# Order of value projection, scores and key copies in a four-layer windowed-attention kernel

## The diff under test

TensorE makes the scores of pairs 2 and 3 ahead of the values of the next quad, where it made them behind. VectorE adds the bias of pair 2 ahead of the value copy, and takes the maximum of pair 2 behind it. ScalarE makes the second of the three key copies in slot 1, behind the query copy, where it stood in slot 2 behind the exponential of pair 1 and the copy of pair 0's transposed weights (12 heads only).

```diff
 # ScalarE
                             act.activation(QT[:, o, :, :].rearrange("p j n -> p (j n)"),
                                            queries_at(l, i), ACT.Copy,
                                            scale=float(C // nh) ** -0.5).then_inc(a_qe, 1)
+                            if nh == 12:
+                                key_slot(1)
                         if s == 2 and on(0):
                             rise(i, 1)
                             turned(i, 0)
                         if s == 2 and nh == 12 and on(1):
-                            key_slot(1)
                             key_slot(2).then_inc(a_ke, 1)
 # TensorE
                         if s == 1 and on(0):
                             turn_pair(i, 0)
+                        if s == 2 and on(0):
+                            wait(a_bi, i.pair(1))
+                            score((2, 3))
                         if s == 2 and on(1):
                             wait(a_qe, i + 1)
 ...
                             last.then_inc(a_v, 1)
                         if s == 2 and on(0):
-                            wait(a_bi, i.pair(1))
-                            score((2, 3))
                             turn_pair(i, 1)
 # VectorE
-                    def bias_and_max(s):
+                    def add_bias(s):
 ...
                         dve.tensor_tensor(dst, scores_of(nh, s), b.rearrange("p (g n) -> p g n", g=4),
                                           ALU.add).then_inc(a_bi, 1)
+
+                    def find_max(s):
+                        u = i.pair(s)
                         wait(a_bi, u)
                         dve.reduce_max(mx[:, s, 0:nh], S[:, s, 0:n].rearrange("p (h k) -> p h k", k=N),
                                        axis=AX.X).then_inc(a_mx, 1)
+
+                    def bias_and_max(s):
+                        add_bias(s)
+                        find_max(s)
 ...
+                        if s == 2 and on(0):
+                            add_bias(2)
                         if s == 2 and on(1):
                             wait(a_v, i + 1)
 ...
                             dve.tensor_copy(dense, made).then_inc(a_vd, 1)
                         if s == 2 and on(0):
-                            bias_and_max(2)
+                            find_max(2)
                         if s == 3 and on(0):
                             bias_and_max(3)
```

## The computation

```python
xn = norm(x)                                  # over the image (layer 0) or the token
xw = windows(roll(xn, (-3, -3)))              # (B*64, 49, 96)
q, k, v = split_heads(xw @ qkv_w + qkv_b)
attn = (q * scale) @ k.T + bias + mask        # mask is an input in layer 0
attn = softmax(attn)                          # over 49 keys
out = (attn @ v) @ proj_w + proj_b
x = x + roll(unwindows(out), (3, 3))
h = gelu(norm(x) @ w1 + b1)                   # layer 3 norms h once more
x = x + h @ w2 + b2
```

## The kernel as it stood

| what | value |
|---|---|
| median of 3 runs | 7762.99 us (7760.24 to 7762.99) |
| profiled execution, own time | 7769.24 us |
| its span | 7767.2 us |
| PE busy | 7330.6 us, 94% |
| DVE busy | 6106.5 us, 79% |
| ACT busy | 4892.0 us, 63% |
| POOL busy | 5306.4 us, 68% |
| granted TensorE clock | 0.991 |
| two key copies, L800, one after the other | 1.06 us |
| bias addition, L1337, 12 heads | 0.77 us |
| value copy, L1382 | 0.56 us |

### Profiler output for the unedited kernel

One profiled execution on the slowest core, in us unless ns is written; L12 is line 12 of the kernel. 1 busy time (PEld: TensorE's weight loads), 2 busy tenths in 40 slices (PEclk: granted clock), 3 DMA queues, 4 the chain that ended last, 5 costly groups with the idle time before them and its releaser, 6 DMA issues.

```text
span 7767.2 us, 310302 instructions
## 1 busy us (share of the span) xinstructions
PE 7330.6 (94%) x109682; PEld 5706.9 (73%) x109682; DVE 6106.5 (79%) x18129; ACT 4892.0 (63%) x8745; POOL 5306.4 (68%) x6567
## 2 busy tenths in 40 slices
PE   7999999999899999999989999999998999999999
PEld 5777777777677777777767777777776777777777
DVE  7868778778786877867878687786787878778677
ACT  5747657467674755746767475674677747567467
POOL 6947657577894766757788475674778857567577
PEclk9999999999999999999999999999999999999999
DMA  2101101010110110101012011010101201011010
GB/s 69 40 6 34 46 18 33 6 43 10 31 46 23 34 44 20 33 5 45 7 34 61 8 34 41 24 33 6 45 3 37 58 11 33 13 27 31 10 43 25
DMA packets 310200, 227.63 MB, mean 29 GB/s; under 512 B 217471, under 2 KB 305858, under 8 KB 306730
## 3 DMA queue, kind: packets, MB, share of 16 engines
q1 hardware_dynamic: 308098, 216.88, 10.5%
q10 hardware_dynamic: 1670, 5.22, 0.2%
HBM read 117.62 MB, written 104.37 MB: 29 GB/s over the span
## 4 chain that ended last, share of the span: by engine, by line
POOL 35%; issue 26%; PE 23%; DVE 7%; POOLq 4%; DVEq 2%; ACT 1%; ACTq 0%
POOL S L683 17%; PE ps L1111 8%; PE ps L1084 8%; POOL G L673 7%; POOL xn L699 4%; POOL rstd L655 4%; DVE xn L1298 2%; DVE bst L1137 2%; PE ps L1098 2%; DVE x L1460 1%; PE ps L929 1%; DVEq L1298 1%; PE ps L961 1%; POOL mv L726 1%; DVE agg L1145 1%
## 5 line engine op out<-in xcount | busy, mean ns | idle before, releaser
L683 POOL TENSOR_TENSOR S<-S,mx 113x588 f32<-113x588 f32 (+1 forms) x2048 | 2057.3, 1008 | 901.1 <-DVE mx L1340 885.5
L806 ACT ACTIVATE S<-S 113x588 f32<-113x588 f32 (+1 forms) x2048 | 1246.3, 609 | 832.8 <-POOL S L683 817.4
L988 PE MATMUL ps<-turn,S 113*123 113x113 f32 (+2 forms) x8704 | 1331.0, 278 | 102.6 <-ACT PT L811 73.5
L1340 DVE TENSOR_REDUCE mx<-S 113x12 f32<-113x588 f32 (+1 forms) x2048 | 1359.6, 664 | 70.7
L811 ACT ACTIVATE PT<-ps 123x490 f32<-123x490 f32 (+1 forms) x2048 | 1049.1, 512 | 458.2 <-PE ps L988 440.3
L988 PEld LDWEIGHTS ps<-turn,S 113*123 113x123 f32 (+2 forms) x8704 | 925.7, 167 | 515.8 <-ACT PT L811 328.6
L1084 PEld LDWEIGHTS ps<-w,G 128*98 128x98 f32 x12288 | 1152.4, 168 | 159.5 <-issue 87.0
L1084 PE MATMUL ps<-w,G 128*98 128x96 f32 (+1 forms) x12288 | 1153.5, 250 | 0.0
L1111 PE MATMUL ps<-h,w 97*128 97x392 f32 x3072 | 1124.7, 503 | 9.1 <-ACT G L894 9.1
L1337 DVE TENSOR_TENSOR S<-ps,bias 113x588 f32<-113x588 f32 (+1 forms) x1536 | 964.9, 628 | 182.2 <-PE ps L977 130.7
L961 PEld LDWEIGHTS ps<-Va,PT 123*49 123x49 f32 (+1 forms) x18432 | 756.2, 125 | 327.0 <-ACT PT L811 256.9
(11 more groups left out here) (106 smaller groups left out, 12175.6 us busy)
## 6 DMA issues: line engine op xcount, KB each, us to landing
v_between<-Vd SPq DMA_DIRECT2D x384, 165.4 KB
Va<-v_between SPq DMA_DIRECT2D x768, 41.3 KB
Vb<-v_between SPq DMA_DIRECT2D x768, 27.6 KB
v_between<-Vd SPq DMA_DIRECT2D x128, 153.1 KB
Vl<-v_between SPq DMA_DIRECT2D x256, 76.6 KB
out_dram<-x SPq DMA_DIRECT2D x15, 1176.0 KB
x<-x_dram SPq DMA_DIRECT2D x14, 1176.0 KB
mask<-mask_dram SPq DMA_DIRECT2D x258, 37.5 KB
```

The lines of the kernel that those rows point to most:

```text
L683: pool.tensor_tensor(v, v, m, ALU.subtract).then_inc(a_sub, 1)
L806: act.activation(S[:, p, 0:nh * N], S[:, p, 0:nh * N], ACT.Exp).then_inc(a_exp, 1)
L988: last = pe.transpose(ps[0:rows, PT_BANK, PAIR * b:PAIR * b + TOK], S[:, p, at:at + rows], turn[:, :])
L1340: dve.reduce_max(mx[:, s, 0:nh], S[:, s, 0:n].rearrange("p (h k) -> p h k", k=N), axis=AX.X).then_inc(a_mx, 1)
```

## A guess before measuring

No engine alone was taken to bound a quad: TensorE and VectorE, both nearly full, hand each other work. From 7763 us, minus 19, minus 20, plus 19 gave 7743; small ScalarE gains made it 7740 us, range 7700 to 7785.

## On the chip

About level: a run takes 0.22% less time than it did.

| | before | after |
|---|---|---|
| median of 12 runs | 7763.42 us (7758.24 to 7776.86) | 7748.79 us (7739.08 to 7755.46) |
| ratio, with its 95% interval | | 0.9978 (0.9971 to 0.9986) |
| profiled execution, own time and span | 7769.24 us, 7767.2 us | 7740.19 us, 7738.1 us |
| layer 0, one steady quad of attention | 10.49 us | 10.20 us |
| layer 1 | 10.26 us | 10.18 us |

What follows compares the result with a forecast made beforehand.

Steps and rivals of the forecast that it cites:

- The key copy fits ScalarE's gap and frees the key bank in layer 0.: 12-head layers: second key copy, about 0.53 us, fits ScalarE's gap (0.99 us in layer 0), freeing the bank 0.5 us sooner.
- Half of that wait counts in layer 0, 0.15 us a quad, 19 us.: Layer 0: input transposes waited 0.29 us for the key copy; half counted, GpSimd being nearly full: 19 us saved.
- The value copy's wait of 0.44 us becomes a wait for the scores: VectorE, layers 1 and 2: addition fills the wait, pair 2's maximum comes 0.06 to 0.1 us sooner, 20 us saved.
- Layer 3's output transposes slip by 0.3 us and half counts: 19 us.: Layer 3: late value copy delays output transposes about 0.3 us; half counted, a GpSimd loop spanning two quads: 19 us lost.
- The opposite way: Late value copy costs 38 us in 12-head layers, 38 in layer 3; key bank nothing: 7819 us; slower given 0.24.
- small gains: Elsewhere on ScalarE: small gains taking the likeliest case from 7743 to 7740 us.

## Afterwards

### Why the prediction was right on the whole, and where it failed

Main cause: the kernel is 14.6 us faster (7748.79 for 7763.42 us, ratio 0.9978, 0.9971 to 0.9986) because gains in the 12-head layers stand against a loss in layer 3 of more than half their size. In steady quads layer 0 gains 37 us, most of it because the earlier key copy frees the key bank for TensorE's input transposes, and layers 1 and 2 gain up to 22 us together; layer 3 loses 36 us, because the scores ahead of the values make the value copy late and the output transposes wait for the bank that it frees. With the values ahead of the scores again in layer 3 alone, the kernel took 7714.29 us, 49 us less than the kernel before: the loss is real and is that layer's.

- **The key copy fits ScalarE's gap and frees the key bank in layer 0.** Right. Made alone, it brought the kernel to 7740.06 us and layer 0 from 10.49 to 10.26 us a quad, and the transposes' wait of 0.29 us was gone. With everything else changed and this copy left in its old place, the kernel took 7776.68 us, slower than before.
- **Half of that wait counts in layer 0, 0.15 us a quad, 19 us.** This term failed. The key copy alone gave 0.23 us a quad, 0.8 of the wait, and both moves 0.29 us, 37 us in all; the order alone gave layer 0 another 0.07 us, which the prediction had not counted there. GpSimd's being nearly full was taken as a brake, but its subtractions still waited for VectorE's maxima: over 140 us of layer 0 for 6.4 us before, 4.2 us with the key copy alone and 3.9 us after, some 0.2 us less a quad. The traces show that it had that room; no run tested GpSimd by itself.
- **The value copy's wait of 0.44 us becomes a wait for the scores, leaving about 0.08 us a quad in layers 1 and 2, 20 us.** The size was near: 0.095 us in layer 2, and in layer 1 0.077 us in the changed kernel, but only 0.03 to 0.06 us in four others with the same first three layers; 16 to 22 us in all. The reason failed. The wait of 0.44 us did become one of 0.38 us, and the maximum of pair 2 did come sooner, by 0.13 us; but it did so without the earlier key copy too, and then layers 1 and 2 gained 0.00 and 0.03 us. The traces show the input transposes later in that kernel (3.50 us after the query copy in layer 2, for 3.27 before and 3.25 with both moves). The key copy alone gave 0.02 and 0.00. The key bank matters in these layers too, once the order has changed, and the sum had given it nothing there.
- **Layer 3's output transposes slip by 0.3 us and half counts: 19 us.** The mechanism was right, the size was missed by 17 us, as much as layer 0's: 0.285 us a quad, 36 us. The transposes slipped by 0.51 us (2.41 to 2.92 us after the query copy), and the next quad's scores with them: its first maximum starts 4.89 us after the query copy before and 5.37 us after. The value copy started 0.56 us later rather than 0.47, and the transposes started 0.15 us behind its end, which the sum had left out. Of the slip 0.56 counted (0.285 of 0.51), and in the kernel with a shorter copy 0.6 (0.125 of 0.21), so "half counts" was near. Where the half comes from shows in the single quads: they took 6.83 and 7.28 us in turn before, 7.07 and 7.28 us with the shorter copy and 7.37 and 7.28 us after, so one of two took the whole slip and the other nothing. That the loop of two quads closes through GpSimd was not shown.
- **The opposite way, in which the late copy holds the transposes in the 12-head layers too (38 us lost there, 38 us in layer 3, nothing from the key bank, 7819 us or, by half, about 7785 us).** The slip is there, the cost is not: in layer 2 they start 3.76 us after the query copy, for 3.63 before and 3.59 with the key copy alone, yet layers 1 and 2 gained. Its 38 us for layer 3 was nearer than the 19 us of the forecast; what it missed is that layer 0 gained 37 us, which it had put at nothing. Its own last figure is loose: half of its two losses beside the 20 us saved make 7781 us, and half of its whole excess 7791 us, for the 7785 us given.

That layer 3's loss comes from TensorE's order is shown by three more runs. With VectorE's order put back in that layer alone (value copy ahead of the addition), it stayed at 7.34 us a quad. With the copy cut from 384 to 96 columns, layer 3 fell to 7.17 us under the new order and stayed at 7.05 under the old: the copy is on the path only where the values come last. The late values are also sent on later by their transfer, but no engine waited for a transfer in 140 us of layer 3, before or after. The values, the transposed outputs and the projection share one bank. The Trainium skill (PSUM — Partial Sum Buffer, "PSUM bank collisions raise a hardware error") asks for guards by bank and 32-partition quadrant rather than by address; by that rule other columns of the bank would not have spared the wait. No run here shows a collision.

The misses nearly cancel, and that is luck: 18 us too little for layer 0 stand against 17 us too little for layer 3's loss. The terms were 19 and 20 us saved, 19 us lost and some 3 us of small gains, 23 us in sum; measured in steady quads it was 37 and 22 saved, 36 lost, 23 in sum. The medians show 15 us. The two traces themselves lie 29 us apart, 24 of them in the attention loops and 5 outside, so the rest is no place in them that the terms left out: the twelve executions of the kernel before differ by up to 19 us (7758.24 to 7776.86), and layer 1's gain by 6 us from kernel to kernel. What differs from one execution to the next was not traced. What also stays open is the exact loop that holds layers 1 and 2 near 10.24 us under either move alone: the waits are read from the traces, and no run took one of them away by itself.

### What to carry to other kernels

Where one change touches stages of different shape, price each apart, by the distance between like instructions in the steady loop, and try it in each stage alone: here a switch for one layer turned 0.2% into 0.6%. Moving work ahead on the engine that feeds two consumers made the second consumer late here by the whole moved piece and more (the value copy by 0.56 us for scores of 0.47 us in layer 3, by 0.85 us for 0.75 us in layer 2), so follow that consumer to whoever waits for the buffer it frees, and add the hand-over behind its end to the slip. Then ask which of two bundled moves earns the gain: one may be worth more alone, and in another stage neither may be worth anything without its partner.

### What the runs showed of the hardware

VectorE's copies out of the matmul banks took 0.56 us for 384 float32 columns and 0.26 us for 96: a quarter of the columns at nearly half the time. The Trainium skill (VectorE: DVE Perf Modes, "The TRN2 errata — SBUF-src ops pay a fixed extra latency per instruction") has (N + 151) / 0.96 ns for a float32 addition of N elements, another instruction than this copy; as an estimate, the same formula would make the copies 557 and 257 ns, and the trace agrees with both.

A record can begin before the one ahead of it on the same engine has ended: in layer 3 after the change the scores' matmuls start at 5450.45 and take 0.47 us, and those of the values start at 5450.85, 0.07 us ahead of that end. That is why starts are compared here wherever there is one.
